# Attention outputs copied once by ScalarE and split on GpSimd, with the projection, the statistics and the late weights moved

## What was changed

ScalarE copies each pair's output once, in fp32, to a buffer of two (o_raw), and frees the PSUM bank by that. GpSimd makes both parts from the copy, between the norms of the second and of the third row block of a step; for the last pair it does so right after the last step. VectorE's subtraction for it goes. In the second step of a batch the next queries are projected first, then the outputs into the values' PSUM bank, and the transposes back come after the next keys. Of the last batch's projection, seven of eight pairs are done before the last pair's values. Statistics of a batch move from the third step of the next batch to the second step of the one after it, except for the last two. The rest of w_q and w_k is split inside the first step, w_o on GpSimd in the third and fourth, and the queries of the second batch wait for that batch's xT alone.

```diff
@@ -313,6 +317,26 @@
                 pool.tensor_tensor(xT_lo[:, b, :], xT_32[:, b, :], xT_hi[:, b, :].bitcast(F32), ALU.subtract
                                    ).then_inc(xT_split, 1)
 
+            def split_wo(half):
+                pairs = slice(half * 4, half * 4 + 4)
+                pool.tensor_copy(wo_hi[:, pairs, :], wo_raw[:, pairs, :]).then_inc(wo_rounded, 1)
+                pool.wait_ge(wo_rounded, half + 1)
+                pool.tensor_tensor(wo_lo[:, pairs, :], wo_raw[:, pairs, :], wo_hi[:, pairs, :].bitcast(F32), ALU.subtract
+                                   ).then_inc(wo_split, 1)
+
+            def split_o(g, p):
+                pool.wait_ge(o_copied, g + 1)
+                if g == 0:
+                    pool.wait_ge(rest_split, 2)
+                if g == 6:
+                    pool.wait_ge(wo_split, 2)
+                if g < PAIRS:
+                    pool.wait_ge(xT_split, min(g + 1, B - 1))
+                pool.tensor_copy(o_hi[:, p, :], o_raw[:, p % 2, :]).then_inc(o_rounded, 1)
+                pool.wait_ge(o_rounded, g + 1)
+                pool.tensor_tensor(o_lo[:, p, :], o_raw[:, p % 2, :], o_hi[:, p, :].bitcast(F32), ALU.subtract
+                                   ).then_inc(o_split, 1)
+
             def norm(p, i):
                 par = p % 2
                 for h in range(2):
@@ -326,6 +350,8 @@
                 norm(p, 3)
                 pool.wait_ge(rsums_ready, 3 * g + 2)
                 norm(p, 2)
+                if before:
+                    split_o(g - 1, (p - 1) % PAIRS)
...
@@ -333,6 +359,10 @@
                     if p == 0:
                         pool.wait_ge(xT_rest_loaded, 16)
                     split_xT(p + 1)
+                if b == 0 and 2 <= p <= 3:
+                    if p == 2:
+                        pool.wait_ge(wo_loaded, 16)
+                    split_wo(p - 2)
...
@@ -349,6 +379,7 @@
                 pool.tensor_tensor(lo, raw, hi.bitcast(F32), ALU.subtract).then_inc(w_split, 1)
 
             attention_steps(step)
+            split_o(B * PAIRS - 1, PAIRS - 1)
...
@@ -451,11 +482,12 @@
                                          pT[:, h, j, j * P:S], start=(j == 0), stop=(j == NT - 1))
                 last.then_inc(o_psum, 1)
 
-            def project_out():
-                for p in range(PAIRS):
-                    last = three(j_bank[:, :], wo_hi[:, p, :], wo_lo[:, p, :], o_hi[:, p, :], o_lo[:, p, :],
+            def project_out(out_bank, pairs):
+                for p in pairs:
+                    last = three(out_bank[:, :], wo_hi[:, p, :], wo_lo[:, p, :], o_hi[:, p, :], o_lo[:, p, :],
                                  start=(p == 0), stop=(p == PAIRS - 1))
-                last.then_inc(y_psum, 1)
+                if PAIRS - 1 in pairs:
+                    last.then_inc(y_psum, 1)
...
@@ -499,7 +531,7 @@
                 pe.wait_ge(t_act, 3 * g + 3)
                 pe.wait_ge(t_dve, 3 * g + 3)
                 if not (g == 0):
-                    pe.wait_ge(o_split, g)
+                    pe.wait_ge(o_copied, g)
...
@@ -522,31 +554,34 @@
                     if b == 0 and p == 1:
                         pe.wait_ge(rest_split, 2)
                     if b == 0 and p == PAIRS - 1:
-                        pe.wait_ge(xT_split, B - 1)
+                        pe.wait_ge(xT_split, 1)
                     project(j_bank, wq_hi, wq_lo, p_next, b_next, q_psum)
 
                 if before:
                     top_transposes(g - 1, p_last)
                 pe.wait_ge(v_copied, g + NT if has_values else B * PAIRS)
+                if after:
+                    next_queries()
                 if finishes_batch:
+                    if b == 1:
+                        pe.wait_ge(wo_split, 2)
+
+                    pe.wait_ge(o_copied, b * PAIRS)
                     pe.wait_ge(o_split, b * PAIRS)
-                    project_out()
-                elif after:
-                    next_queries()
+                    project_out(o_bank, range(PAIRS))
                 if before:
                     next_transposes(g - 1, p_last)
                     pe.wait_ge(exp_ready, 8 * g)
                 scores(par, 2, 1)
                 if before:
                     last_transposes(g - 1, p_last)
-                if finishes_batch:
-                    pe.wait_ge(y_copied, b)
-                    next_queries()
-                    pe.wait_ge(t_dve, 3 * g)
-                    transpose_out()
                 if after:
                     pe.wait_ge(q_split, g + 2)
                     project(j_bank, wk_hi, wk_lo, p_next, b_next, k_psum)
+                if finishes_batch:
+                    pe.wait_ge(y_copied, b)
+                    pe.wait_ge(t_dve, 3 * g)
+                    transpose_out()
...
@@ -573,9 +608,11 @@
             top_transposes(last_g, PAIRS - 1)
             next_transposes(last_g, PAIRS - 1)
             last_transposes(last_g, PAIRS - 1)
+            pe.wait_ge(o_split, B * PAIRS - 1)
+            project_out(j_bank, range(PAIRS - 1))
             outputs_of(last_g, PAIRS - 1)
             pe.wait_ge(o_split, B * PAIRS)
-            project_out()
+            project_out(j_bank, range(PAIRS - 1, PAIRS))
...
@@ -707,15 +744,17 @@
             def tiles_0(g):
                 copy_t(6 * g + 6, pT[:, :, 0, 0:P], t_bank[1][:, 0:2 * P].rearrange("p (h t) -> p h t", t=P))
 
-            def round_o(g, p):
+            def copy_o(g, p):
                 act.wait_ge(o_psum, g + 1)
-                act.activation(o_hi[:, p, :], o_bank[:, :], ACT.Copy).then_inc(o_rounded, 1)
-
-            def copy_y(count):
+                if g > 1:
+                    act.wait_ge(o_split, g - 1)
+                act.activation(o_raw[:, p % 2, :], o_bank[:, :], ACT.Copy).then_inc(o_copied, 1)
+
+            def copy_y(y_bank, count):
                 act.wait_ge(y_psum, count)
                 if not (count == 1):
                     act.wait_ge(yt_psum, count - 1)
-                act.activation(yT_attn[:, :], j_bank[:, :], ACT.Copy).then_inc(y_copied, 1)
+                act.activation(yT_attn[:, :], y_bank[:, :], ACT.Copy).then_inc(y_copied, 1)
 
...
@@ -729,28 +768,30 @@
                 if before:
                     tiles_3(g - 1)
                 exps(g, p, 3, 0)
+                if after:
+                    next_queries()
                 if finishes_batch:
-                    copy_y(b)
-                elif after:
-                    next_queries()
+                    exps(g, p, 3, 1)
+                    copy_y(o_bank, b)
                 if before:
                     tiles_2(g - 1)
-                exps(g, p, 3, 1)
+                if not finishes_batch:
+                    exps(g, p, 3, 1)
                 if before:
                     tiles_0(g - 1)
-                if finishes_batch:
-                    next_queries()
...
                     act.wait_ge(k_psum, g + 2)
                     rounded(k_hi[:, 1 - par, :], j_bank[:, :], k_rounded)
                 exps(g, p, 2, 1)
+                if g == 0:
+                    act.wait_ge(wqk_rest_loaded, 32)
+                    rounded(wq_hi[:, REST], wq_raw[:, REST], rest_rounded, QSCALE)
+                    rounded(wk_hi[:, REST], wk_raw[:, REST], rest_rounded)
...
-                    if b == 0 and p == 1:
-                        act.wait_ge(rest_split, 3)
-                    round_o(g - 1, (p - 1) % PAIRS)
+                    copy_o(g - 1, (p - 1) % PAIRS)
...
@@ -770,18 +811,13 @@
             for j in range(NT):
                 act.wait_ge(v_psum, 1 + j)
                 act.activation(v_sb[:, 0, j, :], (t_bank + s_bank[1])[j][:, :], ACT.Copy).then_inc(v_copied, 1)
-            act.wait_ge(wqk_rest_loaded, 32)
-            rounded(wq_hi[:, REST], wq_raw[:, REST], rest_rounded, QSCALE)
-            rounded(wk_hi[:, REST], wk_raw[:, REST], rest_rounded)
-            act.wait_ge(wo_loaded, 16)
-            rounded(wo_hi[:, :, :], wo_raw[:, :, :], rest_rounded)
             attention_steps(step)
             last_g = B * PAIRS - 1
             tiles_3(last_g)
             tiles_2(last_g)
             tiles_0(last_g)
-            round_o(last_g, PAIRS - 1)
-            copy_y(B)
+            copy_o(last_g, PAIRS - 1)
+            copy_y(j_bank, B)
...
@@ -861,9 +897,6 @@
                 copy_t(6 * g + 5, pT[:, :, 0:2, P:2 * P],
                        t_bank[0][:, :].rearrange("p (h j t) -> p h j t", h=2, j=2))
 
-            def split_o(g, p):
-                subtract(o_lo[:, p, :], o_bank[:, :], o_hi[:, p, :], o_rounded, g + 1, o_split)
...
+            def split_rest():
+                dve.wait_ge(rest_rounded, 1)
+                dve.scalar_tensor_tensor(out=wq_lo[:, REST], in0=wq_raw[:, REST], scalar=QSCALE,
+                                         in1=wq_hi[:, REST].bitcast(F32), op0=ALU.mult, op1=ALU.subtract
+                                         ).then_inc(rest_split, 1)
```

(22 more changed lines are left out.)

## The computation

```python
q = einsum('ntc,hdc->nhtd', x, w_q); k, v likewise
a = softmax(where(causal, -inf, q @ k^T / sqrt(64)))
y = (a @ v).reshape(n, t, 1024) @ w_o
x = layernorm(x + y)
h = gelu(einsum('th,ehi->tei', x, W1) + b1, approximate=False)
out = (einsum('tei,eih->teh', h, W2) + b2)[argmax(x @ Wg + bg)]
x = layernorm(x + out)
```

## Baseline

| what | us |
|---|---|
| median of 3 runs (lowest to highest) | 921.73 (921.7 to 921.96) |
| the profiled execution's own time, and its span | 923.14, 921.3 |
| busy in the span: TensorE, VectorE, ScalarE, GpSimd | 857.6, 643.4, 572.0, 421.7 |
| stretch 192.4 to 278.7 (one batch, 86.3): TensorE, VectorE, ScalarE, GpSimd busy | 84.55, 62.06, 62.63, 33.06 |
| stretch 0 to 28.3: TensorE, VectorE, ScalarE busy | 16.46, 11.96, 15.76 |
| wait of TensorE for GpSimd's xT_lo at the first change of batch | 3.58 |
| longest wait of TensorE for q_lo, in the first step | 4.59 |
| VectorE's bn_stats of a batch (L878, four), within one step | 0.86 |
| GpSimd: cast of 128x512 to fp32r (L311), subtraction of 128x512 (L313) | 0.61, 1.28 |
| GpSimd: power of 128x28 for the inverse deviations (L364), started at 706.50 | 4.82 |
| VectorE: first operation of the expert stage (L1047) started at | 718.52 |

### Profiler output for the unedited kernel

One profiled execution on the slowest core, in us unless ns is written; L12 is line 12 of the kernel. 1 busy time (PEld: TensorE's weight loads), 2 busy tenths in 40 slices (PEclk: granted clock), 3 DMA queues, 4 the chain that ended last, 5 costly groups with the idle time before them and its releaser, 6 DMA issues.

```text
span 921.3 us, 15953 instructions
## 1 busy us (share of the span) xinstructions
PE 857.6 (93%) x5312; PEld 568.8 (62%) x5312; DVE 643.4 (70%) x2111; ACT 572.0 (62%) x1609; POOL 421.7 (46%) x688
## 2 busy tenths in 40 slices
PE   5998999999999999999999999999998589998995
PEld 3665666666666666666666666666665365655563
DVE  4677657767776777587757767776785358788875
ACT  5777657767785777578757867776785232333332
POOL 1556324433343343334424433443655446777664
PEclk9899899999999999999999999999999669999998
DMA  8000000000000000000000000001000000000001
GB/s 274 1 1 2 1 1 1 1 1 1 1 2 1 1 1 2 1 2 1 2 1 1 2 1 2 1 3 45 1 1 1 23 12 12 24 23 23 24 11 35
DMA packets 9900, 12.52 MB, mean 14 GB/s; under 512 B 728, under 2 KB 6112, under 8 KB 9824
## 3 DMA queue, kind: packets, MB, share of 16 engines
q1 hardware_dynamic: 9824, 11.55, 4.0%
HBM read 7.36 MB, written 2.10 MB: 10 GB/s over the span
## 4 chain that ended last, share of the span: by engine, by line
PE 87%; DVE 9%; ACT 1%; issue 1%; POOL 1%; DMA 0%; SPq 0%; ACTq 0%; POOLq 0%; DVEq 0%
PE bank L435 18%; PE bank L442 16%; PE bank L450 16%; PE bank L412 8%; PE bank L414 7%; PE bank L413 7%; PE bank L589 4%; PE bank L590 3%; PE bank L591 3%; PE bank L609 3%; DVE bank L837 2%; DVE pT L851 1%; DVE x_now L1047 1%; DVE ranked L983 1%; DVE stats L878 1%
## 5 line engine op out<-in xcount | busy, mean ns | idle before, releaser
L320 POOL TENSOR_SCALAR probs<-probs,rsums 128x512 f32<-128x512 f32 (+3 forms) x512 | 264.3, 532 | 417.3 <-DVE rsums L843 416.9
L837 DVE CUSTOM_DVE_ANT_0 bank<-bank,mask 128x512 f32<-128x512 f32 (+3 forms) x512 | 243.1, 507 | 118.5 <-PE bank L435 118.5
L692 ACT ACTIVATE probs<-bank,negmax 128x512 f32<-128x512 f32 (+3 forms) x512 | 265.8, 527 | 56.4 <-DVE negmax L837 56.4
L442 PE MATMUL bank<-ident,probs 128*128 128x128 f32 x1280 | 182.2, 281 | 7.4 <-DVE pT L851 5.7
L442 PEld LDWEIGHTS bank<-ident,probs 128*128 128x128 f32 x1280 | 142.8, 142 | 58.2 <-issue 26.5
L851 DVE COPY pT<-bank 128x512 f32<-128x512 f32 (+1 forms) x192 | 123.6, 644 | 76.7 <-PE bank L442 76.7
L450 PE MATMUL bank<-pT,v_sb 128*64 128x512 f32 (+3 forms) x1024 | 152.0, 439 | 0.7 <-ACT pT L698 0.6
L698 ACT ACTIVATE pT<-bank 128x512 f32<-128x512 f32 (+2 forms) x192 | 94.3, 491 | 80.1 <-PE bank L442 77.7
L450 PEld LDWEIGHTS bank<-pT,v_sb 128*64 128x64 f32 x1024 | 68.2, 136 | 77.7 <-issue 58.8
L435 PE MATMUL bank<-k_hi,q_lo 64*128 64x512 f32 (+3 forms) x512 | 106.9, 415 | 0.3 <-ACT probs L692 0.3
L811 ACT ACTIVATE spread<-bank 128x512 bf16<-128x512 f32 x64 | 37.4, 596 | 108.5 <-PE bank L609 95.4
(11 more groups left out here) (142 smaller groups left out, 1389.3 us busy)
## 6 DMA issues: line engine op xcount, KB each, us to landing
x_sb<-x_now SPq DMA_DIRECT2D x8, 256.0 KB, 2.3
out<-out_sb SPq DMA_DIRECT2D x8, 256.0 KB, 2.3
xT<-in_xT SPq DMA_DIRECT2D x1, 1792.0 KB, 10.2
w_raw<-in_W SPq DMA_DIRECT2D x2, 512.0 KB
wv_raw<-in_wvT SPq DMA_DIRECT2D x1, 512.0 KB, 4.6
wo_raw<-in_wo SPq DMA_DIRECT2D x1, 512.0 KB, 11.5
wq_raw<-in_wqT SPq DMA_DIRECT2D x1, 384.0 KB, 5.1
wk_raw<-in_wkT SPq DMA_DIRECT2D x1, 384.0 KB, 5.6
```

What stands on the lines that cost most here:

```text
L320: pool.tensor_scalar(rows, rows, rsums[:, par, i, h:h + 1], 1.0, ALU.mult, ALU.mult).then_inc(normed, 1)
L442: last = pe.transpose(t_bank[t_no][:, n * P:(n + 1) * P], probs[:, par, h, at:at + P], ident[:, :])
L692: act.activation(probs[:, par, h, rows_of(i)], s_bank[slot][h][:, 0:w], ACT.Exp, scale=-1.0, bias=negmax[:, par, i, h:h + 1], accum_out=su ...
L837: dve.tensor_tensor_reduce(out=s, in0=s, in1=mask[:, S - w:S], scale=-1.0, scalar=-MASKED, op0=ALU.add, op1=ALU.min, accum_out=negmax[:, p ...
```

## Timing with the edit

Change in run time: +0.93%.

The changed kernel took 929.84 us (median of 4 runs, 927.26 to 932.40) against 921.72 us (919.65 to 921.96): a ratio of 1.0093, with a 95% interval of 1.0061 to 1.0125. It is slower by about 8 us. The profiled execution is the longest of the four, 932.40 us with a span of 930.4 us, so its difference to the span before, 9.1 us, is a little above that of the medians.

What follows compares the result with a forecast made beforehand. The prediction took TensorE, busy nearly throughout a plain 9.74 us attention step, as the bound. From 921.7 us, less 18.3 given back, plus 14.6, 4.4 and 5 in costs, it got 927.4; predicted 927 us, between 914 and 936.

Steps and rivals of the forecast that it cites:

- priced by its place: Plain attention steps: the split ahead of the last four norms makes TensorE stand still some 0.28 us in each of 52, 14.6 us.
- What the change gives back: Attention: savings at the first change of batch and in third, second and first steps, together 18.3 us.
- The wait for all of xT: First change of batch: it no longer waits for all of xT, 16.30 - 9.74 = 6.6 us saved.
- The statistics that left the third steps of the batches: Third steps: statistics leave them in six of seven batches, 6 x 1.03 = 6.2 us saved.
- The second steps of the batches: Second steps: the q_lo wait goes, a shorter one for the last pair's split comes; 0.6 x 7 = 4 us saved.
- The start: First step: the split of the weights is only moved inside, giving perhaps 1.5 us.
- The term that was too small: End of attention: last pair's split on GpSimd precedes the 4.82 us power, no longer hidden behind the projection; costs 5 us.
- the two causes that were named: End of attention: the last pair's split on GpSimd and the power the expert stage waits for, together 5 us.
- The opposite outcome named in the prediction: Plain steps: norms are just in time, the 14.6 us fall away, time 913 us; faster was given 0.30.

## Afterwards

### Why the prediction was right

**The main cause of the slowdown (929.84 against 921.72 us): GpSimd's new work stands ahead of the norms that TensorE waits for.** GpSimd multiplies each row of probabilities by its inverse sum (the norm) before TensorE may transpose it. The split of a pair's outputs (cast 0.61, subtraction 1.29 us) was placed between the norms of the second and the third row block. The last four norms then ended at 225.02 us in the timeline of one such step, and the weights of the last two transposes were loaded from 225.13 on; a step of the attention that TensorE had filled to the last, 9.74 us, became one of 10.04. That makes 50 steps (44 plain ones and six third steps) x 0.30 = 15.0 us, and 3.9 us more in three short steps of the last batch, in each of which TensorE waited 1.05 to 1.07 us for the norms and some 0.3 us within the transposes. Putting the split behind these norms, with the same work on every engine, gave steps of 9.74 and a time of 910.53 us, 19.3 us below the 929.84 of the changed kernel and 1.25% (1.0 to 1.5%) below the kernel before, which was timed beside it. This shows that the place is the cause of the slowdown: without it the other parts of the change would have won.

**Work on an engine that is half idle was priced by its place.** GpSimd was busy 46% of the span before and 58% after, and had time to spare even in the fullest stretch (60.7 of 77.7 us in the first batch). The prediction took from the rows when the norms would end (about 1.1 us later, near 220.6) and when the transposes need them (220.4), and got 0.28 us a step, 14.6 us in 52 steps; 0.30 was measured, in 51 (these 50 and the step across the first change of batch). The mechanism is the one that the rows show. That the size fits so closely is partly luck, since the two times as written give 0.2. Of the operation itself, the Trainium skill (GPSIMD Engine Reference, 4.1 Engine selection) calls GpSimd about twice as slow as VectorE for elementwise operations of two inputs. The trace agrees: 1.29 us for the subtraction of 128x512 on GpSimd, 0.67 us on VectorE before (from PSUM). The same page of the Trainium skill (1. Specifications) names contention at SBUF interfaces that GpSimd shares with VectorE, for VectorE instructions in a two-port mode or with two inputs from SBUF. No run shows a cost of it here: steps of 9.74 us came back with all of GpSimd's work in them, and a norm took 532 ns on average before and after.

**What the change gives back was read rightly.** The wait for all of xT (the transposed input) at the first change of batch: 6.6 us predicted, 6.3 measured beside a step that has itself grown by 0.3. Only 3.58 of them were TensorE's wait. The prediction took the spacing of the value matmuls, which also holds what came behind the wait in the kernel before, 6 us at a granted clock of 0.50 (window: stretch, length, busy times, then the clock):

```profile
92.20:98.20 6.00, 6.00 (x23) 4.74 (x24) 1.92 (x4) 2.10 (x5) 0.00 (x0) 0.50 0.00 0
```

Half of these 6 us, 3 us, is what the half clock cost, by estimate. In the changed kernel the stretch from 28.3 to 106 has a clock of 1.00.

The statistics that left the third steps of the batches: 6 x 1.03 = 6.2, seen whole with the split moved behind the norms, where those steps went from 10.77 to 9.74. The second steps of the batches: 4 predicted, 3.1 measured; a wait of 0.94 us for q_lo, the remainder of the next queries, went, and the projection now waits 0.49 us for the last pair's split (both read at the first of them). The start: 1.5 predicted, 1.3 in the profile, but it varies by more than that from run to run.

**The term that was too small is the end.** It was put at 5 us, for the split of the last pair on GpSimd and the 4.82 us power that GpSimd makes behind it and that no longer hides behind the projection. From the values of the last but one pair to the expert stage it took 7.6 us more (26.81 against 19.21). By the starts in the two profiles these divide so:

| stretch at the end | before | after | difference |
|---|---|---|---|
| from the last but one values to the next work of TensorE behind the last transposes | 7.58 | 8.89 | +1.31 |
| projection of seven pairs, placed ahead of the last values | 0 | 7.15 | +7.15 |
| from the last values to the projection behind them (the split) | 3.79 | 5.09 | +1.30 |
| the projection behind them, 24 matmuls and 3 | 5.89 | 1.00 | -4.89 |
| from there to the expert stage's first operation (the power) | 1.95 | 4.68 | +2.73 |

So the two causes that were named, the split and the power, make 4.0 us and not 5: part of the power was still hidden, and VectorE waited 2.65 us for it. Two things were left out. The late norms act here once more (1.3 us, the first row). And the projection of seven pairs, placed ahead of the last values, stood in front of all that hangs on these and cost 2.3 us more than it saved behind them (7.15 - 4.89). Part of that is the clock: after waits of 1.03 and 1.97 us for norms TensorE ran at a granted clock of 0.50 for 5.6 us, and at a clock of 1.00, with the split moved behind the norms, the same 21 matmuls took 5.09 us instead of 7.15. With the whole projection put back behind, the time was the same (929.99 us), as the half clock then fell on the last values and the projection. Putting it back gave 2.2 us at the end (24.18 to 21.94) where the split had been moved too. How much of the end the clock makes by itself stays open, as no run holds it fixed.

The opposite outcome named in the prediction, norms that come just in time and 913 us, is what the kernel with the split moved behind the norms nearly shows (910.53).

### What to carry to other kernels

On an engine that runs its instructions in order, idle time is no licence for new work: ask what stands behind the new work in that engine's own order, when it is needed, and whether the engine that needs it is the one that sets the time. A step that is filled to the last by one engine shows a delay of a few tenths of a microsecond in full, and 50 such steps outweigh several larger gains. Behind the last step of a pipeline the same holds for long small operations (here a power of 128x28, 4.83 us): start them where their engine would otherwise wait. Started before the last split, the power ended before its result was needed.

### What the runs showed of the hardware

A wait of 0.27 us of TensorE for GpSimd stood in the profile as "issue" before a weight load, not as a wait for GpSimd; of TensorE's waits only 6.2 us in five places were put down to the norms, three of them in the last short steps and two behind the last step, while the steps had lost some 19 us to them. It was the spacing of equal steps that showed it.

The granted clock fell to half after waits of 1.03 and 1.97 us of TensorE, at the end of the attention, where before the change waits of 1.04, 0.32, 0.61 and 1.41 us at the same place left it at 1.00 (stretch 702 to 717). With the power moved, and the same waits, it stood at half for 2.7 us instead of 5.6. With both the split moved and the projection put back, TensorE waited 1.04, 0.32 and 0.61 us, the clock was still 1.00 at the last values, and it was at 0.50 behind a wait of 2.71 us (694.5 to 697.7).
